# Writing out the loop over the third to seventh batch of a fused adaLN attention and expert kernel

### Which function is being tuned?

```python
mod = (_silu(L0_c) @ L0_wmod).reshape(L0_c.shape[0], 6, 1, -1)
sa, ca, ga, sb, cb, gb = (mod[:, 0], mod[:, 1], mod[:, 2], mod[:, 3], mod[:, 4], mod[:, 5])
...
h = _layernorm(x, axis=-1) * (1 + ca) + sa
x = x + ga * _L0_attn_ref(h, L0_attn_wq, L0_attn_wk, L0_attn_wv, L0_attn_wo)
h = _layernorm(x, axis=-1) * (1 + cb) + sb
x = x + gb * _L0_ffn_ref(h, L0_ffn_w1, L0_ffn_b1, L0_ffn_w2, L0_ffn_b2, L0_ffn_expert_W, L0_ffn_expert_b)
...
# _L0_attn_ref
scores = jnp.einsum('bqd,bkd->bqk', xq, xk) / jnp.sqrt(jnp.asarray(D, x.dtype))
attn = jax.nn.softmax(scores, axis=-1)
out = jnp.einsum('bqk,bkd->bqd', attn, xv)
return jnp.einsum('bsd,ed->bse', out, wo)
...
# _L0_ffn_ref
top_idx = jnp.argmax(expert_probs, axis=-1)
...
for e in range(NUM_EXPERTS):
    mask = onehot[..., e:e + 1]
    expert_out = jnp.einsum('bsh,hd->bsd', hidden_states * mask, expert_W[e]) + expert_b[e]
    routed = routed + expert_out * mask
```

### What does the change do?

The outer loop becomes a Python loop: its body is emitted five times, with the batch number a constant in each copy. The inner loop over steps 2 to 6 of a batch stays a loop, one for each copy. No operation on data, no semaphore and no buffer is changed. Where a wait count or an address hung on the batch number alone it is now a constant, and inside the inner loops it hangs on the step's register alone.

```diff
--- before.py
+++ after.py
@@ -102,7 +102,7 @@
         step(Stages(b, PAIRS - 1, b_like, PAIRS - 1))
     batch(0, 0)
     batch(1, 1)
-    with eng.Fori(2, BATCH - 1) as b:
+    for b in range(2, BATCH - 1):
         batch(b, 2)
     batch(BATCH - 1, BATCH - 1)
 
```

### What does the profiler show before the change?

One profiled execution on the slowest core, in us unless ns is written; L12 is line 12 of the kernel. 1 busy time (PEld: TensorE's weight loads), 2 busy tenths in 40 slices (PEclk: granted clock), 3 DMA queues, 4 the chain that ended last, 5 costly groups with the idle time before them and its releaser, 6 DMA issues.

```text
span 2482.1 us, 57827 instructions
## 1 busy us (share of the span) xinstructions
PE 2341.9 (94%) x16884; PEld 2153.5 (87%) x16885; DVE 1750.7 (71%) x4436; ACT 1122.8 (45%) x2462; POOL 1403.8 (57%) x1500
## 2 busy tenths in 40 slices
PE   7899999999999999999999999999999999999945
PEld 6799988999889988999889998999989998899934
DVE  7766677666786777766787667867678667766643
ACT  3444454445444454444544445444444445544423
POOL 5322343556656666556656656555666656555557
PEclk9999999999999999999999999999999999999965
DMA  5311112334333323333323333433324333333246
GB/s 169 110 56 53 57 62 69 75 78 93 76 82 91 85 72 91 78 86 87 87 69 94 91 74 82 92 74 84 91 70 90 91 74 83 69 78 73 64 89 113
DMA packets 181112, 205.08 MB, mean 83 GB/s; under 512 B 18664, under 2 KB 158184, under 8 KB 180944
## 3 DMA queue, kind: packets, MB, share of 16 engines
q1 hardware_dynamic: 101392, 104.66, 15.7%
q0 software_dynamic: 36672, 50.09, 12.6%
q10 hardware_dynamic: 42880, 48.25, 5.5%
HBM read 124.67 MB, written 78.27 MB: 82 GB/s over the span
## 4 chain that ended last, share of the span: by engine, by line
PE 46%; POOL 18%; issue 17%; DVE 13%; DMA 3%; ACT 2%; DVEq 1%; POOLq 1%; ACTq 0%; SPq 0%
PE O L1505 17%; PE S L1412 16%; PE W L1491 5%; POOL zd L535 5%; POOL out_rows L553 4%; POOL hxl L492 3%; PE M L1412 2%; PE S L1586 2%; DVE r L967 2%; DMA out_rows<-v_stage,perm_all 1%; DVE zd L1202 1%; POOL q_rot L508 1%; PE S L1564 1%; POOL zd L543 1%; DVE ptl L1010 1%
## 5 line engine op out<-in xcount | busy, mean ns | idle before, releaser
L1505 PE MATMUL O<-vh,pth 128*128 128x256 f32 x2048 | 586.5, 286 | 1.1 <-DVE ptl L1010 1.1
L1505 PE MATMUL O<-vh,ptl 128*128 128x256 f32 x2048 | 577.7, 282 | 0.0
L1505 PE MATMUL O<-vl,pth 128*128 128x256 f32 x2048 | 576.0, 281 | 0.0
L715 ACT ACTIVATE pth<-W 128x512 fp32r<-128x512 f32 x512 | 292.3, 598 | 519.1 <-PE W L1491 326.7
L999 DVE TENSOR_REDUCE bank_max<-S 128x1 f32<-128x512 f32 x512 | 346.9, 686 | 177.3 <-PE S L1412 172.0
L1010 DVE TENSOR_TENSOR ptl<-W,pth 128x512 fp32r<-128x512 f32 x512 | 335.4, 682 | 136.0 <-ACT pth L715 135.4
L1412 PE MATMUL S<-kh,qh 128*128 128x512 f32 x1024 | 425.6, 416 | 4.1 <-POOL ql L492 3.0
L707 ACT ACTIVATE prob<-S,neg_max 128x512 f32<-128x512 f32 x512 | 345.3, 688 | 167.3 <-DVE neg_max L1005 151.7
L1412 PE MATMUL S<-kh,ql 128*128 128x512 f32 x1024 | 406.9, 397 | 0.0
L1412 PE MATMUL S<-kl,qh 128*128 128x512 f32 x1024 | 406.8, 397 | 0.0
L1505 PEld LDWEIGHTS O<-vh,pth 128*128 128x128 f32 x2048 | 386.7, 189 | 9.1 <-DVE ptl L1010 2.9
(11 more groups left out here) (258 smaller groups left out, 4955.4 us busy)
## 6 DMA issues: line engine op xcount, KB each, us to landing
zd<-in_expert_b SPq DMA_DIRECT2D x162, 128.0 KB, 3.0
q_in<-q_rotated SPq DMA_DIRECT2D x64, 256.0 KB
x<-in_x SPq DMA_DIRECT2D x64, 256.0 KB
out_rows<-x ACTq DMA_DIRECT2D x64, 256.0 KB
z_rows<-zc ACTq DMA_DIRECT2D x64, 256.0 KB, 3.6
xa<-in_x SPq DMA_DIRECT2D x61, 256.0 KB
q_rotated<-q_rot ACTq DMA_DIRECT2D x56, 256.0 KB, 3.1
cs<-cos_table SPq DMA_DIRECT2D x61, 128.0 KB
```

Source lines behind the costliest of these rows:

```text
L715: act.activation(pth[:, k % 2, :], W[k % 2][:, :], ACT.Copy).then_inc(p_high, 1)
L1505: last = pe.matmul(O[:, 0:DIM], l_[:, k % 2, js], r_[:, t, :], start=(k == 0 and j == 0 and l_ is pth and r_ is vh), stop=(k == KB - 1 and ...
```

### How long did it take before?

| | before |
|---|---|
| median of 3 runs | 2484.1 us (2481.54 to 2484.32) |
| profiled execution | 2483.84 us, span 2482.1 us |
| instructions in the span | 57827 |
| PE busy | 2341.9 us (94%) |
| PEld busy | 2153.5 us (87%) |
| DVE busy | 1750.7 us (71%) |
| POOL busy | 1403.8 us (57%) |
| ACT busy | 1122.8 us (45%) |
| instruction queues q8 and q14 | 168 packets, 2.07 MB |

### What was expected?

TensorE was taken to bound the middle of the kernel and GpSimd's chain the batch edges; a 0.4 us gain and a 2.2 us loss enclosed the sum, about +0.9 us, giving 2485.0 us, between 2479.0 and 2490.5 us.

### Faster or slower?

The edit hardly moved the run time (+0.21%).

| | before | written out |
|---|---|---|
| median of 13 runs | 2484.1 us (2480.7 to 2485.35) | 2489.32 us (2484.95 to 2491.88) |
| profiled execution | 2483.84 us, span 2482.1 us | 2489.53 us, span 2487.7 us |
| instructions in the span | 57827 | 56082 |
| PE busy | 2341.9 us | 2344.1 us |
| ratio of the times | | 1.0021, 95% interval 1.0013 to 1.0030 |

The written-out kernel is 0.2% slower, with 1745 instructions fewer in the span and the same 16884 matmuls.

The account below looks back on a forecast made before the run.

Parts of the forecast that it names:

- What bounds the edge: Batch edges: GpSimd's chain sets the time with or without the jump; a removed jump gives back 0.1 us, 0.4 for four.
- The rival that the prediction named: Outer-loop jumps: if GpSimd loses time there too, 1.83 us return four times, 7.3 us, 2476.8 us; faster by over 0.2%: 0.14.
- the clock's term: Behind the written-out edge: TensorE leaves the single longer wait a little slower, costing 0.5 us a batch, 2.2 us for four.
- The entries of the inner loops: Entries of the inner loops: longer code may delay an engine there; no size given; slower by over 0.2% got 0.12.

### Why was the prediction right in its mechanism and short in one term?

In this part an edge is the stretch from the router's matmul in the last step of a batch to that in the first step of the next, the step behind it goes from there to the router's matmul of the second step, and a period goes from the once-a-batch matmuls of `place` to those of the next batch.

The written-out kernel took 2489.32 us, 0.21% more than before (0.13 to 0.30%). The prediction said 2485.0 us, between 2479.0 and 2490.5, and gave 0.12 to a kernel slower by over 0.2%. What it said about the engines held; the price of one effect was too low.

**What bounds the edge: right.** The prediction read that GpSimd's chain of indirect adds, rotations, gathers and the router's low part sets the time across a batch edge, so that removing the jump would win 0.1 us an edge although TensorE visibly waited 1.8 to 2.3 us there. The edges whose clock stays up take 40.98 us with the jump and 40.85 and 40.97 us without. The removed wait came back as wait for GpSimd: 1.09 us became 2.97 us from batch 3 to 4. With GpSimd's rotation of q cut to 16 columns at the edges, 2 us shorter, the written-out edge shrank by 2 us.

**The rival that the prediction named did not come true.** That the 1.8 us would come back at each jump, 7.3 us in all, did not happen. It happens in part only once GpSimd is out of the way: with its rotation of q cut in both forms, edges in which the clock stayed up took 39.77 and 40.39 us with the jump and 38.93 and 38.94 us without.

**The step that failed: the size of the clock's term.** The prediction put "a little slower" behind the single longer wait at 0.5 us a batch, 2.2 us in all, or about +0.9 us as likeliest. The four periods grew by 5.66 us, 1.42 us each. The steps behind the edges alone grew by 5.43 us, from 36.3 to 36.6 us to 37.7 to 37.8 us. That is the main cause of the slower kernel: TensorE now waits 2.9 to 3.3 us in one piece at each edge and its granted clock over the next 4 us is 0.57 to 0.64, where the jump's own delay of ScalarE had split the wait in two (1.83 and 1.09 us from batch 3 to 4) and the clock had stayed at 1.00 behind both. With the wait filled by 22 matmuls nobody needs, the written-out kernel, its code as long as ever, took 2478.93 us instead of 2489.32, with every step behind an edge at 36.3 us; a filling of 6 such matmuls in the loop kernel won nothing (2483.76 us). With the late exponentials put back by five copies on ScalarE, and no jump, the steps behind fell to 36.3 us too, though the median of that kernel, 2485.34 us, is not clearly apart from the written-out one's: its edges had grown, and in one of them the clock fell behind the wait for the exponentials.

**Why the term came out small.** It was taken from whole batch periods: 296.32 us over the one edge without a jump against 295.78 us on average over the four jumps. But these periods held a second event, which comes with and without a jump. The rank matmul, the small one that numbers the tokens of each expert, waits 1.5 us for its input in the last step of a batch. Behind that wait TensorE's clock also falls, at some edges and not at others, and in the kernel before such an edge took 42.3 to 42.4 us instead of 41.0. Three of the four jump periods had it and the reference period did not, which hid most of the difference. Step by step the same trace gave 38.12 us behind the edge without a jump against 36.3 to 36.6 us behind the jumps, 1.7 us an edge or 6.8 us for four.

The clock in the kernel before, by windows, behind the rank matmul of the edge from batch 2 to 3 (slow) and of the one from 3 to 4 (not):

```profile
922.00:926.00 4.00, 3.33 (x16) 2.78 (x17) 3.90 (x14) 0.31 (x2) 1.42 (x2) 0.73 0.00 0
...
1218.00:1222.00 4.00, 3.39 (x21) 2.86 (x22) 3.90 (x14) 0.30 (x2) 1.44 (x2) 1.00 0.00 0
```

Both rows begin in the last 0.6 us of that wait, which lasted 1.50 us in the one and 1.52 us in the other; the clock is 0.73 in the first and 1.00 in the second.

**The entries of the inner loops, for which the prediction had no price.** No loss was seen there: in batches 2, 3, 4 and 6 the step that leads into the inner loop takes 37.31 to 37.34 us, and took 37.42 to 37.44 before. In batch 5 that step takes 39.66 us instead of 37.43, which is 2.2 of the 5.66 us. Ahead of it VectorE waits 1.13 us for a store of the rotated q to land, and in it TensorE waits 1.25 us for exponentials. The store's issue on ScalarE's queue and VectorE's operation behind it, first in batch 4 and then in batch 5:

```profile
1281.93 0.35 ACTq L676 DMA_DIRECT2D q_rotated<-q_rot  x1
1284.24 0.69 DVE L1139 TENSOR_TENSOR q_rot<-row_no,slot_row 128x512 bf16<-128x512 bf16 x1
...
1578.36 0.35 ACTq L676 DMA_DIRECT2D q_rotated<-q_rot  x1
...
1581.87 2.26 DVE L1139 TENSOR_TENSOR q_rot<-row_no,slot_row 128x512 bf16<-128x512 bf16 x1 [1.13 <-DMA q_rotated<-q_rot]
```

Both stores are issued 32.5 us after the router's matmul of the first step, so the one in batch 5 was not issued late; it took longer to land. The step is about as long (39.4 to 39.7 us) in the traces of three of the four experiments on the written-out code, and in none of the traces with the loop. With the filled wait it was absent, although VectorE waited 0.87 us for the same store in batch 6 there and the step behind took 37.31 us. So what delays the store stays open, and that its delay is what lengthens the step is read from the order of the rows and not tested.

**What the sum comes to.** Edges 2.0 us shorter (the slower kind of edge came twice instead of three times), steps behind them 5.4 us longer, one step 2.2 us longer: 5.6 us of the 5.66 us. The prediction had no term for the slower kind of edge, whose smaller number took 2.0 us off, and none for the long step of batch 5, which put 2.2 us on. That these two nearly cancel is luck, and so in part is that the measured time, 1.2 us below the upper end of the stated range, lies within it.

### What carries over to other kernels?

A visible wait at a loop's jump was worth 0.1 us or less here, as another engine's chain spanned the same stretch; look for an edge of the same work without the jump in the same trace before forecasting a gain. When a change merges two short waits of TensorE into one, read the granted clock behind it, step by step and not over whole periods, as periods mix in other events. A wait that can't be removed can be filled: matmuls whose result is thrown away brought the written-out kernel from 0.2% slower than the one with the loop to 0.15% faster (ratio 0.9985, 0.9976 to 0.9994).

### What did the hardware show that was not expected?

- TensorE's clock fell to its lower level (a granted clock of 0.57 to 0.64 over the next 4 us) behind waits for GpSimd of 1.75 to 1.77, 2.2 and 2.9 to 3.3 us, all 12 times they occurred at a batch edge in the eight traces, and not behind those of 1.39 us and less. Behind waits of 1.8 to 2.5 us for the exponentials at the same edges it fell in 3 of 17 cases, none of them in the kernel before, and behind the wait of 1.5 to 1.7 us for the rank matmul's input at 21 of 48 edges. It did not fall behind a wait of 1.73 us for GpSimd in the last step of a batch, which came up once, in the kernel with the filled wait. So the length of a wait alone doesn't tell; what does was not tried.
- The jump back of the outer loop delays ScalarE and VectorE. From the router's matmul in the last step of a batch to the first exponential of the next it is 23.52 us over the jump from batch 3 to 4 and 21.81 us over the edge without a jump, 1.7 us less; to VectorE's statistics it is 26.40 and 23.71 us, 2.7 us less. The rows of the kernel before, from the timelines of ScalarE and VectorE, first over the edge without a jump (its router's matmul starts at 612.49) and then over the jump (1204.79):

```profile
634.30 0.69 ACT L707 ACTIVATE prob<-S,neg_max 128x512 f32<-128x512 f32 x1 [1.64 <-DVE neg_max L1005]
...
636.20 0.75 DVE L925 BATCH_NORM_STATS2 statsC<-x 128x6 f32<-128x256 f32 x2
...
1228.31 0.69 ACT L707 ACTIVATE prob<-S,neg_max 128x512 f32<-128x512 f32 x1 [3.18 <-issue]
...
1231.19 0.75 DVE L925 BATCH_NORM_STATS2 statsC<-x 128x6 f32<-128x256 f32 x2 [2.78 <-issue]
```
